# Projecting the last five batches behind the routed rows, into DRAM tensors of their own

## The edit

Batches 0 to 26 are projected and stored as before. Then come the 256 routed rows, as number 27 of the order, and the last five batches (27 to 31, numbers 28 to 32) behind them. Those five are stored to `xl_late` and `asrc_late`; a first scatter puts the routed rows over `asrc_dram` and then `xl_dram`, and a second one, in frame -1 of the last stage, over both late tensors. `wide` of batch 0 is loaded when the two scatters of the terms have landed; `xl` of batches 0 and 1 when those of the rows have. From batch 27 on the loads read the late tensors, with the queue's loop two turns shorter for it. ScalarE copies out and stores the last two numbers in frame -1, behind the two groups of `relus`. GpSimd makes the edge masks of batches 0 and 1 in the middle, after `BM_Z`, instead of in frames -2 and -1. A fifth `xl` buffer is added: numbers 28 to 32 use buffers 2 and 4 in turn.

```diff
--- before.py
+++ after.py
@@ -92,12 +92,15 @@
     XW = XF + 2 * H1
     ZD, XD = 4, 4
     ZT_AT = 25
+    LATE = 27
     P_BASE, P_COLMAX, P_EARLIER, P_RSTD, P_RSTD2 = 7, 8, 8 + ST, 9 + ST, 10 + ST
 
     ...
     xl_dram = nc.dram_tensor("xl_dram", (NTOK + SL, H1 * F1 + 2 * H1), F32, kind="Internal").ap()
     asrc_dram = nc.dram_tensor("asrc_dram", (NTOK + SL, H1), F32, kind="Internal").ap()
+    xl_late = nc.dram_tensor("xl_late", (NTOK + SL, XW), F32, kind="Internal").ap()
+    asrc_late = nc.dram_tensor("asrc_late", (NTOK + SL, H1), F32, kind="Internal").ap()
     ...
@@ -143,7 +146,7 @@
         ...
         zt_in = [sb(f"zt_in_{s}", [P, 2, KD, N], F16) for s in range(ZD)]
-        xl = [sb(f"xl_{s}", [P, NT, XW]) for s in range(XD)]
+        xl = [sb(f"xl_{s}", [P, NT, XW]) for s in range(XD + 1)]
         mask_ds = pair("mask_ds", [P, NT, N])
         b2_b = sb("b2_b", [P, D])
         ew_hi = sb("ew_hi", [P, KD, EM * D], F16)
@@ -180,6 +183,7 @@
         ...
         spare = sb("spare", [P, ST])
+        dest_u = sb("dest_u", [P, ST], U32)
 
 
 
@@ -227,7 +231,6 @@
         ...
         dest = sb("dest", [P, ST])
-        dest_u = sb("dest_u", [P, ST], U32)
         xg = sb("xg", [P, ST, D])
         zr = sb("zr", [P, ST, D])
         zrT = sb("zrT", [P, KD, SL])
@@ -307,7 +310,9 @@
         x_loaded, adj_loaded, xk_loaded = (events2(s, 16) for s in ("x_loaded", "adj_loaded", "xk_loaded"))
         x1_stored, zt_stored = events2("x1_stored", 16), events2("zt_stored", 16)
         zt_loaded = [sem(f"zt_loaded_{s}") for s in range(ZD)]
-        xl_stored = [sem(f"xl_stored_{s}") for s in range(XD)]
+        xl_stored = [sem(f"xl_stored_{s}") for s in range(XD + 1)]
+        asrc_scattered = sem("asrc_scattered")
+        late_scattered = sem("late_scattered")
         half_made, xl_kept = sem("half_made"), sem("xl_kept")
 
 
@@ -356,18 +361,26 @@
         vec_link2 = vec_link.go_on(STEPS + 2, 2 * LINKS_B)
         out_stored = [e.go_on(STEPS) for e in zt_stored]
 
+        def at_slot(k):
+
+            return k % XD if k <= LATE else (2, XD)[(k - LATE - 1) % 2]
+
+        def used_slot(k):
+
+            return sum(n != LATE and at_slot(n) == at_slot(k) for n in range(k))
+
         def near(i, g, d):
 
             return i + (g + d) // 2, (g + d) % 2
 
-        def frames(frame, eng):
+        def frames(frame, eng, loops=STEPS - 3):
 
             for f in range(-2, 2):
                 frame(f // 2, f % 2, lambda d, f=f: 0 <= f + d < B)
-            with eng.Fori(0, STEPS - 3) as r:
+            with eng.Fori(0, loops) as r:
                 for g in range(2):
                     frame(r + 1, g, lambda d: True)
-            for f in range(B - 4, B + 2):
+            for f in range(2 * loops + 2, B + 2):
                 frame(f // 2, f % 2, lambda d, f=f: 0 <= f + d < B)
 
         block = ctx.enter_context(nc.Block())
@@ -458,15 +471,19 @@
                              allow_slow_non_contiguous=True).then_inc(s_dma2, 16)
             sp.dma_start(tok_row[:, :], flat[0].partition_broadcast(P)).then_inc(s_dma2, 16)
 
+            def is_late(i, g):
+                return isinstance(i, int) and 2 * i + g >= LATE
+
             def load_xl(i, g):
-                sp.dma_start(xl[g][:, :, :], tiles(xl_dram[bass.ds((i * 2 + g) * N, N), :]))\
-                    .then_inc(xl_loaded2[g].sem, 16)
-
-            def load_wide(i, g, even=0):
-                rows = bass.ds((i * 2 + g) * N, N)
+                rows = (xl_late if is_late(i, g) else xl_dram)[bass.ds((i * 2 + g) * N, N), :]
+                sp.dma_start(xl[g][:, :, :], tiles(rows)).then_inc(xl_loaded2[g].sem, 16)
+
+            def load_wide(i, g):
+                if is_late(i, g):
+                    sp.wait_ge(late_scattered, 4 * 16)
+                rows = (asrc_late if is_late(i, g) else asrc_dram)[bass.ds((i * 2 + g) * N, N), :]
                 sp.dma_start(wide[g][:, :, :].rearrange("p n h -> p (n h)"),
-                             asrc_dram[rows, :].rearrange("n h -> (n h)").partition_broadcast(P))\
-                    .then_inc(wide_loaded[g].sem, 16)
+                             rows.rearrange("n h -> (n h)").partition_broadcast(P)).then_inc(wide_loaded[g].sem, 16)
 
             def load_adj(i, g):
                 sp.dma_start(adj_in[g][:, :, :], tiles(adj_t[i * 2 + g])).then_inc(adj_loaded2[g].sem, 16)
@@ -496,11 +513,12 @@
             sp.wait_ge(mask_ready.sem, mask_ready.after_all(STEPS))
             for g in range(2):
                 load_adj(0, g)
-            sp.wait_ge(routed_stored, 96)
+            sp.wait_ge(asrc_scattered, 32)
             load_wide(0, 0)
+            sp.wait_ge(routed_stored, 64)
             for g in range(2):
                 load_xl(0, g)
-            frames(frame2, sp)
+            frames(frame2, sp, (LATE - 5) // 2)
             for g in range(2):
                 sp.wait_ge(out_stored[g].sem, out_stored[g].after_all(STEPS))
 
@@ -573,6 +591,23 @@
                     .then_inc(s_pool, 1)
             pool.wait_ge(s_step, BM_VAR)
             nc.gpsimd.tensor_tensor(rstd[0][:, :], var[0][:, :], minus_half[:, :], ALU.pow).then_inc(s_pool, 1)
+
+            def edge_mask(i, g):
+                pool.wait_ge(adj_loaded2[g].sem, adj_loaded2[g].now(i))
+                apart(pool)
+                nc.gpsimd.tensor_scalar(mask_ds[g][:, :, :], adj_in[g][:, :, :], 0.0, MASKED,
+                                        ALU.is_le, ALU.mult).then_inc(adj_used2.sem, 1)
+                pool.wait_ge(adj_used2.sem, adj_used2.now(i, g + 1))
+                apart(pool)
+
+                nc.gpsimd.affine_select(out=mask_ds[g][:, :, :], in_=mask_ds[g][:, :, :],
+                                        compare_op=ALU.not_equal, fill=0.0, base=0,
+                                        pattern=[[P, NT], [-1, N]], channel_multiplier=1)\
+                    .then_inc(mask_ready2.sem, 1)
+
+            pool.wait_ge(s_step, BM_Z)
+            for g in range(2):
+                edge_mask(0, g)
             pool.wait_ge(s_step, BM_NEW)
             for a in range(ST):
                 nc.gpsimd.indirect_dma_start(out=x1_dram, in_=xg[:, a, :], in_offset=None,
@@ -580,16 +615,23 @@
                     .then_inc(routed_stored, 16)
             pool.wait_ge(s_step, BM_VAR2)
             nc.gpsimd.tensor_tensor(rstd[0][:, :], var[0][:, :], minus_half[:, :], ALU.pow).then_inc(s_pool, 1)
+            def scatter(rows_dram, src, done):
+                for a in range(ST):
+                    nc.gpsimd.indirect_dma_start(out=rows_dram, in_=src(a), in_offset=None,
+                                                 out_offset=bass.IndirectOffsetOnAxis(ap=dest_u[:, a:a + 1], axis=0))\
+                        .then_inc(done, 16)
+
+            def routed_rows(a):
+                return xl[at_slot(LATE)][:, a, :]
+
+            def routed_terms(a):
+                return xl[at_slot(LATE)][:, a, XF:XF + H1]
+
             for s in range(XD):
-                pool.wait_ge(xl_stored[s], 32 * (B // XD))
-            pool.wait_ge(xl_kept, B + 1)
-            for a in range(ST):
-                nc.gpsimd.indirect_dma_start(out=xl_dram, in_=xl[B % XD][:, a, :], in_offset=None,
-                                             out_offset=bass.IndirectOffsetOnAxis(ap=dest_u[:, a:a + 1], axis=0))\
-                    .then_inc(routed_stored, 16)
-                nc.gpsimd.indirect_dma_start(out=asrc_dram, in_=xl[B % XD][:, a, XF:XF + H1], in_offset=None,
-                                             out_offset=bass.IndirectOffsetOnAxis(ap=dest_u[:, a:a + 1], axis=0))\
-                    .then_inc(routed_stored, 16)
+                pool.wait_ge(xl_stored[s], 32 * sum(at_slot(k) == s for k in range(LATE)))
+            pool.wait_ge(xl_kept, LATE + 1)
+            scatter(asrc_dram, routed_terms, asrc_scattered)
+            scatter(xl_dram, routed_rows, routed_stored)
 
             def frame2(i, g, has):
                 j, h = near(i, g, 1)
@@ -603,19 +645,9 @@
                     nc.gpsimd.tensor_tensor(masked2[:, :, :], wide2[:, :].unsqueeze(1).broadcast_to([P, NT, N]),
                                             mask_ds[g][:, :, :], ALU.add).then_inc(masked2_ready.sem, 1)
                 if has(2):
-                    pool.wait_ge(adj_loaded2[g].sem, adj_loaded2[g].now(i + 1))
                     if has(0):
                         pool.wait_ge(masked2_ready.sem, masked2_ready.now(i, g + 1))
-                    apart(pool)
-                    nc.gpsimd.tensor_scalar(mask_ds[g][:, :, :], adj_in[g][:, :, :], 0.0, MASKED,
-                                            ALU.is_le, ALU.mult).then_inc(adj_used2.sem, 1)
-                    pool.wait_ge(adj_used2.sem, adj_used2.now(i + 1, g + 1))
-                    apart(pool)
-
-                    nc.gpsimd.affine_select(out=mask_ds[g][:, :, :], in_=mask_ds[g][:, :, :],
-                                            compare_op=ALU.not_equal, fill=0.0, base=0,
```

(57 more changed lines are left out.)

## The program it belongs to

```python
x = x + _L0_gnn_ref(_layernorm(x), adj, Wq, Wk, Wv, Wo)            # masked attention, 8 heads
x = x + _L0_ffn_ref(_layernorm(x), gate_w, experts)                # routing over all 8192 tokens
x = x + _L1_gnn_ref(adj, _layernorm(x), W1, att_src1, att_dst1, b1, W2, ...)
x = x + _L1_ffn_ref(_layernorm(x), expert_weights, expert_biases, mixer_w, mixer_b)

def _L0_ffn_ref(x, gate_w, experts):
    cg = sinkhorn(gates)                       # 8 iterations over all tokens
    vals, idx = top_k(cg.T, n // e)            # 32 tokens for each of 8 experts
    outputs = einsum(routed, experts) * (vals > 0.5)
    return s / (c + 1)                         # added at the chosen tokens only

def gat_layer(x, mask, W, a_src, a_dst, bias, concat):
    xl = (x @ W).reshape(B, N, H, F)           # H 4, F 128 in the first of two layers
    asrc, adst = einsum(xl, a_src), einsum(xl, a_dst)
    e = leaky_relu(asrc[:, :, None, :] + adst[:, None, :, :], 0.2)
    e = where(mask[..., None], e, NEG_INF)
    return einsum('bsdh,bshf->bdhf', softmax(e, axis=1), xl) + bias
```

## Where the time went without the edit

| | |
|---|---|
| median of 3 runs | 1625.9 us |
| profiled execution | 1626.85 us |
| its span | 1625.1 us |
| PE busy | 1491.4 us (92%) |
| DVE busy | 1291.2 us (79%) |
| ACT busy | 1126.9 us (69%) |
| POOL busy | 459.1 us (28%) |
| PE busy, 800 to 820 us | 8.34 us |
| PE busy, 820 to 840 us | 1.11 us |
| PE busy, 900 to 940 us | 39.34 us |

### Its profile

The page is one execution under the profiler, slowest core; times in us unless marked ns, Lnnn a source line. Parts: engine busy times, 40 slices in busy tenths (PEclk is TensorE's granted clock), DMA queues, the critical chain, the costliest instruction groups (busy, mean ns, idle before and its releaser), DMA issues. The chain is left out here.

```text
span 1625.1 us, 38735 instructions
## 1 busy us (share of the span) xinstructions
PE 1491.4 (92%) x12390; PEld 1077.0 (66%) x12390; DVE 1291.2 (79%) x4209; ACT 1126.9 (69%) x3247; POOL 459.1 (28%) x314
## 2 busy tenths in 40 slices
PE   4999999999999999898827999999999999999998
PEld 3778888887888887444425666666666666666664
DVE  5799999999999997585124888888888888888886
ACT  2778777778787786253257777877777787777761
POOL 1111121111111210010055435434543543454320
PEclk9999999999999998899968999999999999999999
DMA  3112112222122112767332222222222222222100
GB/s 111 47 66 71 65 65 70 79 71 65 65 71 65 65 54 73 246 199 221 119 130 59 79 78 78 71 83 85 73 76 78 78 71 84 84 74 75 60 21 20
DMA packets 108082, 135.73 MB, mean 84 GB/s; under 512 B 16842, under 2 KB 78314, under 8 KB 107772
## 3 DMA queue, kind: packets, MB, share of 16 engines
q1 hardware_dynamic: 86172, 109.46, 21.3%
q10 hardware_dynamic: 21440, 24.52, 5.0%
q0 software_dynamic: 416, 1.06, 0.2%
HBM read 91.84 MB, written 43.17 MB: 83 GB/s over the span
## 5 line engine op out<-in xcount | busy, mean ns | idle before, releaser
L670 ACT ACTIVATE probs<-masked,negmax 128x256 f32<-128x256 f32 x512 | 253.7, 510 | 31.7 <-DVE negmax L1271 31.7
L1533 DVE SCALAR_TENSOR_TENSOR acc<-big,coef_low,acc 128x256 f32<-128x256 f32 x448 | 216.5, 483 | 47.7 <-PE big L1051 33.3
L534 POOL TENSOR_TENSOR rstd<-var,minus_half 128x2 f32<-128x2 f32 x96 | 68.0, 708 | 624.0 <-DVE var L1196 623.9
L1271 DVE CUSTOM_DVE_ANT_0 masked<-big,mask_nm 128x256 f32<-128x256 f32 x512 | 186.3, 420 | 29.9 <-issue 11.6
L626 POOL TENSOR_TENSOR wide_masked<-wide,mask_ds 128x1024 f32<-128x1024 f32 x64 | 185.3, 2922 | 11.9 <-POOL mask_ds L615 9.0
L1205 DVE SCALAR_TENSOR_TENSOR probsT_lo<-turn,probsT_hi 128x512 f16<-128x512 f32 x256 | 164.5, 684 | 17.2 <-ACT probsT_hi L639 16.7
L639 ACT ACTIVATE probsT_hi<-turn 128x512 f16<-128x512 f32 x256 | 139.7, 601 | 21.3 <-PE turn L910 21.2
L1051 PE MATMUL big<-ew_hi,z_lo 128*128 128x512 f16 x512 | 153.0, 381 | 0.0
L1051 PE MATMUL big<-ew_hi,z_hi 128*128 128x512 f16 x512 | 152.7, 380 | 0.1
L1051 PE MATMUL big<-ew_lo,z_hi 128*128 128x512 f16 x512 | 152.7, 380 | 0.0
L897 PE MATMUL big<-kT,qT 32*128 32x256 f32 x1024 | 146.7, 406 | 2.8 <-DVE v_lo L1205 2.3
(11 more groups left out here) (263 smaller groups left out, 3508.1 us busy)
## 6 DMA issues: line engine op xcount, KB each, us to landing
xl_dram<-xl ACTq DMA_DIRECT2D x32, 520.0 KB, 4.9
xl<-xl_dram SPq DMA_DIRECT2D x32, 520.0 KB, 3.5
wide<-asrc_dram SPq DMA_DIRECT2D x32, 512.0 KB, 3.9
x_in<-in_x_dram SPq DMA_DIRECT2D x32, 256.0 KB, 2.7
adj_in<-in_adj_dram SPq DMA_DIRECT2D x32, 256.0 KB, 3.0
x_keep<-in_x_dram SPq DMA_DIRECT2D x32, 256.0 KB, 2.8
x_dram<-x SPq DMA_DIRECT2D x32, 256.0 KB, 2.2
zt_dram<-z2T SPq DMA_DIRECT2D x32, 256.0 KB, 2.1
```

The source lines that it names most:

```text
L670: ins = nc.scalar.activation(probs[u % 2][:, k, :], masked[u % 2][:, k, :], ACT.Exp, bias=negmax[g][:, u, k:k + 1], scale=-1.0, accum_out= ...
L1271: ins = nc.vector.tensor_tensor_reduce(masked[u % 2][:, k, :], big4(0 if u == 0 else 1)[:, k, :], mask_nm[g][:, k % 2, :], -1.0, -2 * MASK ...
L1533: ins = nc.vector.scalar_tensor_tensor(out=acc[cg][:, t, :], in0=bank[t][:, b * D:b * D + D], scalar=coef_low[cg][:, t, 2 * two + b:2 * tw ...
```

## On the chip

Run time went down by 0.73%.

The changed kernel takes 1614.64 us (median of 9 runs, 1610.96 to 1619.64) where the kernel before, timed beside it, takes 1627.13: a ratio of 0.9927, 95% interval 0.9915 to 0.9938. That is 12 us off, in the direction forecast, but 8 us short of the forecast gain of 20, and just above the forecast range of 1599 to 1614. The forecast counted from 1625.9 us, the median of the first three runs, so 1.2 us of the distance to its 1606 lie in the kernel before. The profiled execution took 1613.21 us, its span 1611.5 against 1625.1.

What follows compares the result with a forecast made beforehand. The prediction took a chain from routed rows to first transposes as the bound: transposes 18 us earlier, with 3 us given back, plus 2 us of clock, together 20 of 1625.9 us, giving 1606 us, range 1599 to 1614.

Steps and rivals of the forecast that it cites:

- The bound: Ahead of the last stage: a chain from routed rows to first transposes binds, not an engine's work; TensorE idle 27.84 us.
- carry over to the end almost one for one: From the last stage's first transposes on, TensorE is nearly full, so an earlier start there shortens the whole almost equally.
- The start of the chain: Routed rows to load of `wide`: the load would start near 798 us instead of 818.66, 20 to 21 us earlier.
- The 18.5 us of five batches: Transposing of the routed rows: with two batches ahead instead of seven, it comes about 18.5 us earlier, near 785.5.
- the 2.5 us of the two scatters no longer waited for: Load of `wide`: terms go first, so it waits for two scatters rather than four, some 2.5 us more gained.
- The masks: Edge masks of batches 0 and 1: moving the first frees nothing, the second isn't waited for; no gain counted.
- the term for what is given back: Load of `wide` to first transposes: late stores sharing DMA engines and ScalarE's two copies and stores cost 3 us.
- The term for the clock: First frame: TensorE's gap shrinks from 28 us to about 9, half clock of 820 to 840 us mostly goes, worth 2 us.
- The forecast's slower side: First frames slip 20 us beyond the start won, through late ScalarE work and second scatter: about 1636 us; chance 0.02.

## Afterwards

### Why the direction was right and the size wrong

**What made the kernel faster: the routed rows are projected behind 27 batches instead of 32.** With the old order put back and all else of the change kept, the kernel took 0.9991 of the time before (0.9974 to 1.0009); with the new order 0.9927. The bound was named rightly: a chain from the routed rows to the first transposes of the last stage, during which TensorE stood idle for 27.84 us. It was shortened by 13.96 us at its end, and the span fell by 13.6 (12 by the timed runs), so the start of the last stage did carry over to the end almost one for one, as forecast.

**The start of the chain was sized rightly.** Forecast: the load of `wide` begins near 798 us instead of 818.66; the trace has 798.23. The 18.5 us of five batches (18.05 at the transposing of the routed rows) and the 2.5 us of the two scatters no longer waited for (2.6 with the old order of projection) are both there. The masks were rightly left out of the sum: with both masks back in the frames, load to transposes took 26.84 us against 26.70.

**The step that failed is the term for what is given back: 3 us were forecast between the load and the first transposes, and it was 6.5.** That stretch took 20.23 us before and 26.70 after. The 3 us were one round figure for ScalarE's two copies and for the stores that share the DMA engines with the first loads, worked out from no row. The runs divide the loss:

- Loads. `relus` of batch 0 came 11.83 us after the load of `wide` instead of 7.19. About 2 us are the new order of the scatters: the rows now go behind the terms and land while `wide` is loaded, so that `xl` is loaded late (9.12 us with the old order of projection, 9.50 without the late stores). Another 2.3 us are the stores of the late batches, which are under way at that time. The Trainium skill, "DMA: Bandwidth & Descriptors", section "Issuing engines are not separate DMA queues", says that DMAs started by the scalar, sync or gpsimd engine end up on the same 16 DMA engines and interleave; the trace agrees, with a row scatter that landed in 5.8 us instead of 2.8.
- Copies. Without the two copies of the last batches on ScalarE, and their stores, `relus` to transposes took 9.18 us instead of 14.87. The kernel before took 13.04 there, 2.67 of them in a wait for VectorE that is spoken of below. In the changed kernel the second of them also waited 1.37 us for a buffer, whose 4 KB store of terms took 10.83 us to land behind the loads. Without the stores that stretch was 12.42.
- These don't add up: 4.8 us came back without the stores and 5.4 without the copies, but only 6.0 without both. Load to transposes then took 20.68 us, no better than the kernel before, because a third limit stood behind them: VectorE's row maximum takes 3.08 us instead of 0.42 while GpSimd's addition of 2.85 us runs, and ScalarE waited 2.19 us for it. The kernel before had paid for this in the same place (3.06 us, a wait of 2.67). The Trainium skill, "SBUF — State Buffer", section "SBUF: two separate sides", has the rule: VectorE and GpSimd share a port pair as an exclusive lock, and a VectorE operation with two SBUF inputs blocks against a GpSimd operation that reads SBUF. The trace agrees: both tiles of the row maximum lie in SBUF, and here as in the kernel before it ended 0.28 us behind GpSimd's addition.

**The term for the clock failed too.** 2 us were counted in the first frame for a shorter idle time of TensorE, 9 us instead of 28, from which the half clock of 820 to 840 us should mostly go. The gap was 13.32 us, and the transposes behind it took 4.01 us as before, at a granted clock of 0.50 (1.2 GHz) in both kernels. Even without the two copies, with a gap of 7.95 us, they took 4.00. The first products behind them took 3.72 us instead of 5.14, a difference of 1.4 in these two profiles, but the gap doesn't explain it: with the old order of projection and a gap of 25.66 us they took 3.72 as well, and behind the gaps of 7.95 and 8.54 us (without the copies, and without the late stores) 5.89 and 6.02, mostly at 0.50. No gain of the clock is shown to come from the change.

**What I hadn't looked for: the routed projection itself can run at half clock.** In the old place it followed seven batches without a pause and then 2.7 us of waiting, and ran at full clock. In the new place it follows two batches, 8 us of work without a pause, and a wait of 2.8 to 3.1 us. In four of five profiles with that wait left open, the granted clock was 0.67 to 0.69 over 5 us, half clock for part of them, and the first scatter came 1.5 to 2.9 us later than in the fifth. With the wait filled with matmuls it kept 1.00, in one profile. This may be part of why the timed gain (12 us) is below the profile's (13.6), whose own run kept the clock; that was not shown, since the filled kernel's time (0.992, 0.9898 to 0.9941) can't be told from the changed one's.

**Part of the difference stays open.** From the first to the last batch (from VectorE's second write of `hT` of batch 0 to that of batch 31) the last stage took 732.74 us in the profile before, 734.16 in the changed kernel, and 734.25 in the run with the old order. So the 1.4 us of the lead that the profiles lose there don't come from the new order. Whether they are variation between runs is not shown: there is one profile of the kernel before, and all seven with a part of the change in them have 733.9 to 734.3.

Together, by the profiles: 20.4 us won at the load and 6.5 given back up to the transposes leave 14.0; behind these the first products win 1.4, the last stage loses 1.4 and its end 0.4, which gives the span's 13.6 of the 20 forecast. The forecast's slower side, that the late work holds the first frames by 20 us, was the right place to look at, but a third of that size; its 1636 us don't follow from it: 20 us lost against 20 won come to the 1626 of the kernel before, and nothing was named for the other 10.

### What to carry to other kernels

Work that is moved out from under a chain doesn't vanish: the batches, copies and stores moved behind the routed rows fell into the very stretch that the shortened chain now uses, and with the new order of the scatters they gave back 6.5 of 20.4 us. Price each of them in its new place: which transfers are in flight beside it, which buffer it waits for, which engine's order it stands in. And ask what ends last once it is removed: here two losses of 5 us each were worth 6 together, since a third stood behind them that the kernel before had paid for as well.

### What the runs showed of the hardware

- A scatter by indirect DMA of two times 128 rows landed in 2.8 us (each half) with no large load beside it, and in 5.2 and 6.4 (median 5.8) with a 512 KB load and 520 KB stores; with the load and without these stores the median was 3.9, 4.8 and 5.2 in three runs.
- A 4 KB store of terms, 16 bytes a row, landed 10.83 us after its issue, with two loads of 520 KB and one of 512 KB issued within 1.2 us of it. In the changed kernel it, and not the 520 KB store issued just before it (9.3 us), ended ScalarE's wait.
- TensorE's granted clock fell to the half level (1.2 instead of 2.4 GHz) in a wait of 2.8 to 3.1 us after 8 us of work without a pause, or within 0.5 us behind it, in four profiles of five, with a wait of the same length (2.82 us and 2.81 us) in one that fell and the one that didn't. The Trainium skill, "TensorE: Matmul & The Clock Gate", section "What's actually happening", calls the throttled state the default, which activity releases; the one profile with the wait filled fits that, at 1.00, but one of the five with the wait open stayed at 1.00 too.
